# Eight batches turned by DMA within the last recurrent pass, a reordered head, and a bias made by GpSimd

## What was changed

Batches 0 to 7 are finished by the first turn of pass four. They are now transposed in 32x32 blocks by VectorE during the second turn, two batches at a time, written to DRAM and read back in block order by SyncE's queue, and added to X by GpSimd. TensorE turns only batches 8 to 15. GpSimd makes bias_w in four parts during the first turn of pass four, in the space of wT, fc_n and the first weights of the passes; ScalarE's, GpSimd's and VectorE's work on it in the head is removed. In the head, ln_std moves ahead of cube_out(2), and the first split of the normalised rows ahead of the last split of P squared.

```diff
-        H_BANK = (0, 1, 2, 3, 4, 5, 3, 6, 7, 4, 5, 3, 6, 7, 6, 7)
-        H_EARLY = 6
+        H_BANK = {8: 0, 9: 1, 10: 2, 11: 3, 12: 4, 13: 5, 14: 3, 15: 6}
+        H_FIRST, H_EARLY = 8, 4
...
+            @block.sync
+            def _(sp):
+                for k in range(EARLY // 2):
+                    sp.wait_ge(s_et, 2 * k + 2)
+                    if k >= 2:
+                        sp.wait_ge(s_em, 16 * BLOCKS * (k - 1))
+                    sp.dma_start(e_rows[k % 2], e_turned[:].rearrange("p b s x -> p b (s x)")).then_inc(s_el, 16)
+                    sp.wait_ge(s_el, 16 * (k + 1))
+                    if k == 1:
+                        sp.wait_ge(s_mp, STEPS)
+                    if k >= 2:
+                        sp.wait_ge(s_ex, 2 * (k - 1))
+                    for b in range(BLOCKS):
+                        sp.dma_start(e_raw[k % 2][b * STREAM:(b + 1) * STREAM].rearrange("p a s x -> p a (s x)"),
+                                     e_rows[k % 2][:, b].rearrange("(a p) x -> p a x", a=BLOCKS)).then_inc(s_em, 16)
+                sp.wait_ge(s_em, 16 * BLOCKS * (EARLY // 2))
...
+                def early_add(b):
+                    pool.wait_ge(s_em, 16 * BLOCKS * (b // 2 + 1))
+                    xb = X[:, b].rearrange("p t (a j) -> p t a j", a=BLOCKS)
+                    rows_b = e_raw[b // 2 % 2][:, :, b % 2].rearrange("p a (t j) -> p t a j", t=NT)
+                    nc.gpsimd.tensor_tensor(xb, rows_b, xb, ALU.add).then_inc(s_ex, 1)
+
+                def bias_part(part):
+                    if part == 0:
+                        for s in range(2):
+                            pool.wait_ge(s_mm[s], spans[-1].gates0)
+                        pool.wait_ge(s_scaled, KB)
+                        pool.wait_ge(s_p2c, 2)
+                    if part in (1, 3):
+                        pool.wait_ge(s_b, part)
+                    for t in range(NT):
+                        if part == 0:
+                            last = nc.gpsimd.tensor_scalar(bias_w[:, t], R_of[:, 2], p2[:, t:t + 1], None, ALU.mult)
+                        elif part == 1:
+                            last = nc.gpsimd.tensor_tensor(bias_w[:, t], bias_w[:, t], R_of[:, 0], ALU.add)
+                        elif part == 2:
+                            last = nc.gpsimd.tensor_scalar(scaled_R[:, t], R_of[:, 1], p1[:, t:t + 1], None, ALU.mult)
+                        else:
+                            last = nc.gpsimd.tensor_tensor(bias_w[:, t], bias_w[:, t], scaled_R[:, t], ALU.add)
+                    last.then_inc(s_b, 1)
...
                         if w.p == 3:
                             beside_p3(len(w.steps) * i + n)
+                        if w.p == SKIPS and i == 0 and 2 <= n < 6:
+                            bias_part(n - 2)
+                        if w.p == SKIPS and i == 1 and n >= 5:
+                            early_add(n - 5)
+                for b in range(3, EARLY):
+                    early_add(b)
...
-                for b in range(H_EARLY):
-                    if b == 4:
-                        pe.wait_ge(s_cell[1], LAST_CELL)
+                for b in range(H_FIRST, H_FIRST + H_EARLY):
                     h_turn(b)
...
+                        if w.p == SKIPS and i == 1:
+                            for b in EARLY_AT.get(n, ()):
+                                early_blocks(b)
+
+                EARLY_AT = {0: (0,), 1: (1,), 2: (2,), 3: (3,), 4: (4, 5), 5: (6, 7)}
+
+                def early_blocks(b):
...
+                    if b >= 2:
+                        dve.wait_ge(s_el, 16 * (b // 2))
+                    nc.vector.transpose(e_turned[:, :, b % 2].rearrange("p a (t i) -> p a t i", t=NT),
+                                        H[:, b].rearrange("p (t a j) -> p a t j", t=NT, a=BLOCKS)).then_inc(s_et, 1)
...
-                add_x(dve, 0)
                 new_h(*prior(spans[-1], spans[-1].ITERS, 0))
...
-                h_turns(6, 7)
-                for b in (7, 8):
-                    pe.wait_ge(s_pow3, b - 6)
-                    h_turn(b)
+                h_turn(12)
+                h_turn(13)
+                pe.wait_ge(s_hx, 4)
+                h_turn(14)
+                pe.wait_ge(s_pow3, 1)
+                h_turn(15)
                 pe.wait_ge(ln.ready[0], 2)
                 first_rows(0)
                 aggregate(bank[1][:], HN[0], PT).then_inc(s_y, 1)
-                h_turns(9, 14)
                 pe.wait_ge(s_p2lo, NT)
                 aggregate(bank[2][:], HN[0], P2T).then_inc(s_y, 1)
-                h_turns(14, B)
...
+                ln_std(act, ln, 0)
                 cube_out(2)
-                ln_std(act, ln, 0)
...
-                for t in range(NT):
-                    nc.scalar.activation(bias_w[:, t], M_and_R[:, 2, :, 1], ACT.Identity, scale=p2[:, t:t + 1]).then_inc(s_b, 1)
...
                 for u in range(NT):
+                    if u == NT - 1:
+                        ln_split(pool, ln, 0, 0)
                     pool.wait_ge(s_p2hi, u + 1)
                     nc.gpsimd.tensor_tensor(P2T[1][:, u], P2f[:, u], as_f32(P2T[0][:, u]), ALU.subtract).then_inc(s_p2lo, 1)
-                ln_split(pool, ln, 0, 0)
...
-                for t in range(NT):
-                    pool.wait_ge(s_b, t + 1)
-                    nc.gpsimd.tensor_tensor(bias_w[:, t], bias_w[:, t], M_and_R[:, 0, :, 1], ALU.add).then_inc(s_b0, 1)
...
-                add_x(dve, 1)
-                dve.wait_ge(s_hx, 2)
+                dve.wait_ge(s_ex, EARLY)
                 ln_first_stats(dve, ln)
-                add_x(dve, 2)
+                add_xs(8, 9)
                 ln_rstd(dve, ln, 0)
-                add_xs(3, 6)
-                dve.wait_ge(s_hx, 4)
+                add_xs(9, 14)
                 ln_stats(dve, ln, 1)
-                add_xs(6, 9)
+                add_xs(14, B)
                 y_lo_parts(0, 0, range(0, 1))
-                add_xs(9, 14)
                 ln_rstd(dve, ln, 1)
                 y_lo_parts(0, 0, range(1, KB))
-                add_xs(14, B)
-                for t in range(NT):
-                    dve.wait_ge(s_b0, t + 1)
-                    last = nc.vector.scalar_tensor_tensor(out=bias_w[:, t], in0=M_and_R[:, 1, :, 1], scalar=p1[:, t:t + 1],
-                                                          in1=bias_w[:, t], op0=ALU.mult, op1=ALU.add)
-                    if t < 2:
-                        blocks(1, t)
-                last.then_inc(s_b, 1)
+                for t in range(2):
+                    blocks(1, t)
                 y_lo_parts(0, 1, range(KB))
-                dve.wait_ge(s_b, NT + 1)
+                dve.wait_ge(s_b, 4)
```

More of the change, by code:

```diff
@@ L113, in graph_stack_kernel @@
         XN = [sb(top, f"XN{s}", [P, NT, D]) for s in range(2)]
+        XN_at = nc.sbuf_base - 4 * 2 * N
         HN = [sb2(top, f"HN{s}", [P, NT, D]) for s in range(2)]
+        HN_at = nc.sbuf_base - 4 * 4 * N
         def col(name, i=0):
@@ L252, in as_moved @@
             return x.rearrange("p (a t j) -> p t a j", t=NT, a=BLOCKS)
+        bias_at = nc.sbuf_base
         lstm = top.enter_context(ExitStack())
@@ L1174, in graph_stack_kernel @@
             s_hx = sem(c, "l1_x_added")
+            EARLY = B // 2
+            e_turned = nc.alloc_sbuf_tensor_at("early_turned", [P, BLOCKS, 2, P], f32, offset=HN_at)
+            e_raw = [nc.alloc_sbuf_tensor_at(f"early_moved_{n}", [P, BLOCKS, 2, P], f32, offset=at)
+                     for n, at in enumerate((HN_at + 4 * 2 * N, XN_at))]
+            e_rows = [nc.dram_tensor(f"early_rows_{n}", (P, BLOCKS, 2 * P), f32, kind="Internal").ap() for n in range(2)]
+            s_b = sem(c, "bias_parts_ready")
+            bias_w = nc.alloc_sbuf_tensor_at("bias_w", [P, NT, KI, D], f32, offset=bias_at)
+            scaled_R = nc.alloc_sbuf_tensor_at("scaled_R", [P, NT, KI, D], f32, offset=WihT_at + 4 * SKIPS * GATES * D)
+            R_of = C.rearrange("p (o k) c d -> p k o c d", k=KB)[:, :, :, 1]
+            s_et = sem(c, "early_blocks_turned")
+            s_el = sem(c, "early_blocks_in_dram")
+            s_em = sem(c, "early_blocks_moved")
+            s_ex = sem(c, "early_x_added")
             def h_turn(b):
@@ L1181, in add_x @@
             def add_x(dve, b):
-                dve.wait_ge(s_ht, b + 1)
+                dve.wait_ge(s_ht, b - H_FIRST + 1)
                 xb = X[:, b].rearrange("p t f -> p (t f)")
@@ L1402, in turn @@
                             new_cell(w, i, t, s)
+                        if w.p == SKIPS and i == 1:
[3 more added lines that the diff above has]
+                def early_blocks(b):
+                    if b == 0:
+                        for stream in range(2):
+                            dve.wait_ge(s_hf[stream], spans[-1].done(0, SKIPS - 1) + 1)
+                    if b >= 2:
+                        dve.wait_ge(s_el, 16 * (b // 2))
+                    nc.vector.transpose(e_turned[:, :, b % 2].rearrange("p a (t i) -> p a t i", t=NT),
```

(16 more changed lines are left out.)

## What the kernel has to compute

```python
h = relu(layernorm(x)); x = x + L1(h, adj)    # second layer
h = relu(layernorm(x)); x = x + L2(h, adj)    # third layer
# L1: after two graph convolutions, windows of p = 1..4 nodes go through an LSTM
for p in 1..4:
    nw = 512 // p
    last = lstm_last(Wih[p-1], Whh[p-1], bih[p-1], bhh[p-1], windows(h, nw, p))
    h = h.at[:, arange(nw) * p + (p - 1), :].set(last)
# L2: eight Euler steps
h = x @ fc_in_w.T + fc_in_b
for _ in range(8):
    h = h + dt * (alph * 0.5 * (adj @ h - h) + h @ w_eff - h + x0)
```

## Where the time went without the edit

| what | before |
|---|---|
| median of three | 1144.5 us (1144.46 to 1144.81) |
| profiled execution, its time | 1144.85 us |
| profiled execution, its span | 1143.1 us |
| PE busy | 1125.9 us, 98% of the span |
| DVE busy | 671.6 us, 59% |
| ACT busy | 559.0 us, 49% |
| POOL busy | 411.6 us, 36% |
| PE busy in 508.00 to 519.00, the end of the last pass | 11.00 us |
| PE busy in 526.00 to 541.00, within the head | 14.01 us |
| PE busy in 560.00 to 620.00, in the loop | 60.00 us |

### Its profile

The page is one execution under the profiler, slowest core; times in us unless marked ns, Lnnn a source line. Parts: engine busy times, 40 slices in busy tenths (PEclk is TensorE's granted clock), DMA queues, the critical chain, the costliest instruction groups (busy, mean ns, idle before and its releaser), DMA issues.

```text
span 1143.1 us, 15661 instructions
## 1 busy us (share of the span) xinstructions
PE 1125.9 (98%) x5308; PEld 932.2 (82%) x5308; DVE 671.6 (59%) x1522; ACT 559.0 (49%) x1030; POOL 411.6 (36%) x439
## 2 busy tenths in 40 slices
PE   8999999999999999999999999999999999999998
PEld 7784588887877878877888989888888888888887
DVE  5866877764566777778654545545444544544333
ACT  5888755547877666667222223312333514424222
POOL 4773122297848997516620222124210101001000
PEclk8999999999999999999999999999999999999999
DMA  9000000000000000001111101011010020021011
GB/s 348 3 1 0 1 1 0 0 1 1 1 1 1 1 1 1 1 1 37 38 37 38 37 18 37 18 38 33 1 37 16 22 74 33 5 73 37 18 57 38
DMA packets 32330, 31.56 MB, mean 28 GB/s; under 512 B 3089, under 2 KB 26386, under 8 KB 31378
## 3 DMA queue, kind: packets, MB, share of 16 engines
q1 hardware_dynamic: 32130, 30.81, 8.1%
q10 hardware_dynamic: 144, 0.02, 0.0%
HBM read 19.29 MB, written 11.53 MB: 27 GB/s over the span
## 4 chain that ended last, share of the span: by engine, by line
PE 69%; DVE 5%; ACT 2%; issue 0%; POOL 0%; POOLq 0%; DVEq 0%; ACTq 0%
PE bank L56 20%; PE bank L58 20%; PE bank L57 20%; PE bank L1554 3%; PE bank L1556 3%; PE bank L1555 3%; ACT lstm_tanh L1335 1%; DVE H L1377 1%; ACT lstm_gate_g L1330 1%; DVE bank L1369 0%; DVE lstm_cell L1371 0%; DVE bank L1377 0%; DVE lstm_hs_hi L1382 0%; DVE lstm_hs_lo L1384 0%; DVE lstm_cell L1364 0%
## 5 line engine op out<-in xcount | busy, mean ns | idle before, releaser
L191 POOL CAST HN_hi<-XN 128x512 fp32r<-128x512 f32 x62 | 38.0, 613 | 496.5 <-ACT XN L183 367.8
L1330 ACT ACTIVATE bank<-bank,lstm_bias 128x512 f32<-128x512 f32 (+2 forms) x164 | 105.7, 646 | 39.7 <-PE bank L58 38.5
L183 ACT ACTIVATE XN<-X,shift,rstd 128x128 f32<-128x128 f32 (+1 forms) x256 | 105.4, 487 | 5.5 <-DVE shift L175 4.8
L193 POOL TENSOR_TENSOR HN_lo<-XN,HN_hi 128x512 fp32r<-128x512 f32 x62 | 80.4, 1296 | 5.0
L56 PE MATMUL bank<-lstm_x_hi,WihT_hi 128*128 128x512 f32 (+2 forms) x190 | 75.3, 396 | 2.2 <-DVE lstm_hs_lo L1384 1.5
L1213 POOL TENSOR_TENSOR lstm_x_lo<-H,lstm_x_hi 128x512 fp32r<-128x512 f32 (+2 forms) x55 | 75.2, 1366 | 4.5
L58 PE MATMUL bank<-lstm_x_hi,WihT_lo 128*128 128x512 f32 (+2 forms) x190 | 73.2, 385 | 0.0
L57 PE MATMUL bank<-lstm_x_lo,WihT_hi 128*128 128x512 f32 (+2 forms) x190 | 73.0, 384 | 0.0
L2143 DVE SCALAR_TENSOR_TENSOR H_lo<-bank,H_hi 128x512 fp32r<-128x512 f32 x64 | 44.3, 692 | 38.6 <-ACT H_hi L2065 38.1
L1647 ACT ACTIVATE Z_hi<-H 128x512 fp32r<-128x512 f32 x16 | 10.2, 634 | 109.0 <-DVE H L1799 109.0
L1799 DVE TENSOR_TENSOR H<-bank,bias_w 128x384 f32<-128x384 f32 x64 | 35.5, 556 | 47.5 <-PE bank L1556 47.2
(11 more groups left out here) (330 smaller groups left out, 3350.1 us busy)
## 6 DMA issues: line engine op xcount, KB each, us to landing
block_rows<-H SPq DMA_DIRECT2D x14, 256.0 KB, 2.0
H<-block_rows SPq DMA_DIRECT2D x56, 64.0 KB, 2.0
block_rows<-S3T SPq DMA_DIRECT2D x14, 256.0 KB, 2.0
S_moved<-block_rows SPq DMA_DIRECT2D x56, 64.0 KB, 2.0
X<-x_dram SPq DMA_DIRECT2D x3, 1024.0 KB, 10.1
out_dram<-X SPq DMA_DIRECT2D x12, 256.0 KB, 2.3
H<-adj_dram SPq DMA_DIRECT2D x4, 256.0 KB, 4.4
AT_raw<-adjT_dram SPq DMA_DIRECT2D x1, 1024.0 KB, 15.1
```

The costliest lines, as they stand in the source:

```text
L183: last = nc.scalar.activation(XN[s][:, t], X[:, bass.ds(2 * of + s, 1), t].rearrange("p a f -> p (a f)"), ACT.Relu, bias=shift[:, s, t:t + ...
L193: eng.tensor_tensor(HN[s][1][:], XN[s][:], as_f32(HN[s][0][:]), ALU.subtract).then_inc(ln.ready[s], 1)
L1330: nc.scalar.activation(out[:, 0:w.cc(i)], bank[4 * s + g][:, 0:w.cc(i)], ACT.Tanh if g == G_ else ACT.Sigmoid, bias=lstm_bias[:, 4 * (w.p ...
```

## On the chip

The edit hardly moved the run time (-0.24%).

| what | before | after |
|---|---|---|
| median | 1144.66 us (9 runs, 1144.25 to 1146.08) | 1142.23 us (9 runs, 1141.21 to 1143.38) |
| ratio, 95% interval | | 0.9976 [0.9967, 0.9986] |
| profiled execution: time, span | 1144.85, 1143.1 us | 1141.72, 1140.0 us |
| PE busy | 1125.9 us | 1120.8 us |
| POOL busy | 411.6 us | 433.5 us |

The kernel is faster by 2.4 us by the medians, and by a quarter of one per cent by the ratio, whose interval is 1.6 to 3.8 us. The two traces can be cut at four places of TensorE's work that both have: the first product of pass four, the first turn of H behind it, the third product with M in the first group, and the end.

The account below looks back on a forecast made before the run. The tensor engine was taken to bound the kernel: 1144.5 - 4.9 (head) + 1.6 (wait in the last pass) = 1141.2 us, between 1138.8 and 1143.8, with chances of 0.70 for faster, 0.22 same, 0.08 slower.

Parts of the forecast that it names:

- without a gap to the end of the passes: Tensor engine: said to run without a gap to the end of the recurrent passes, and almost so in the next head.
- 32 turns: Head: 32 of the 64 turns of H leave the tensor engine, about 0.11 us each, about 3.5 us saved.
- The wait for the bias: Head: the tensor engine's wait of 1.36 us for the first bias sum should go, counted as 1.4 us gained.
- The wait for the first normalised rows: Head: the wait for these rows was to stay about as long as it was, with no gain counted.
- The price in pass four: First half of the last pass: GpSimd's bias parts and splits, from 444.0, make the tensor engine wait about 1.6 us.
- the sixth split: Last pass, GpSimd: splits of steps three to six end near 472.0; the tensor engine wants the sixth near 470.4.
- a line through 128 and 256 columns: GpSimd's bias multiply in the last pass: 384 columns about 1.17 us by the step from 128 to 256, four 4.7 us.
- a late arrival of the last moved blocks: Before the statistics, where the vector engine waits for all eight sums: 7 us late would give about 1148 us.
- gaps of 0.70 us: Last pass: vector transposes of the moved turns were placed where the vector engine has gaps of 0.7 us.

## Looking back

### Why the prediction was right in its sum and off in two terms

The prediction was 1141.2 us, a gain of 4.9 us in the head less 1.6 us lost in the last pass. Measured were 1142.23 us, 2.4 less than before. In the profiled executions the head gave 5.88 us and the pass took 2.52, which is 3.4 us net; the spans differ by 3.1, and the interval of the ratio, 1.6 to 3.8 us, holds both. The direction, the place of the gain and the place of the loss were right; both sizes were too small, by 1.0 and by 0.9 us. That the net comes so near to the forecast 3.3 us is luck: the two errors cancel. One reading was loose and touches no term: TensorE did not quite run without a gap to the end of the passes, as it waits once in pass four for VectorE, 0.39 us before the change and 0.35 after it.

**What made the kernel faster: 32 turns left TensorE's queue.** The prediction priced a turn at 0.11 us, from 20 in 2.35, and the 32 at 3.5. By the starts of TensorE's instructions they gave 3.63. Nothing else in the head took that time back, as TensorE's waits there became shorter too. With the early rows (batches 0 to 7, turned by VectorE and DMA) and the reordered head alone, and the bias left in the head, the head took 26.90 us and not 31.76, and the kernel ran at 0.9959 [0.9944, 0.9973] of the time before, against 0.9976 [0.9967, 0.9986] for the whole change.

**The wait for the bias.** The prediction took 1.4 us off for the wait before the third product with M. The stretch from the first to the third of these products fell from 4.56 to 3.04 us, 1.52. With the bias move alone the head fell by 1.60 us, and with only the bias put back into the changed kernel's head it rose by 1.02. So the term was right, and worth 1.0 to 1.6 us by what else is in the head.

**The wait for the first normalised rows: missed.** The prediction said that it "stays about as long as it was". It fell from 0.99 to 0.41 us. Undoing the two reorderings of the head made it 0.84, so 0.43 of the 0.58 us are the order: GpSimd no longer splits a last tile of P squared ahead of the rows that TensorE waits for.

**The price in pass four: right mechanism, wrong size.** The prediction let GpSimd begin its bias work at the end of pass three, summed parts and splits to a backlog, and had the sixth split late by 1.6 us. It was 2.5 us, in two waits. Three things make the 0.9 us of difference, each about 0.3. A multiply took 1.244 us and not the 1.17 that a line through 128 and 256 columns gave, so two parts of four took 4.92 us each and not 4.7. That line was drawn through multiplies by one constant; the trace before had multiplies by a column of scalars, as the bias needs them, of 0.605 us at 128 columns and 1.568 at 512, which give 1.25 at 384. GpSimd began 0.33 us after TensorE's first product of the pass, not with it. And TensorE wanted the sixth split 26.27 us into the pass (470.25 less 443.98 before the change) and not 26.4, and lost some 0.16 more in starting again behind the wait.

The wait of 1.15 us for the fifth split, which the prediction doesn't have, is a part of the 2.5 us and nothing on top: GpSimd worked from 444.60 to the end of the sixth split at 472.89 without a wait, so TensorE could not have had that split sooner if it had not waited for the fifth.

That it is the order of GpSimd's queue, and not GpSimd's work as such, is shown by the run with the same bias sums cut into eight halves, one behind each of eight splits: both waits were gone, pass four took 75.8 us instead of 77.7, and the kernel 1138.88 us, 0.9941 [0.9924, 0.9957] of the time before. These 2 us of the pass are what the change left behind. In the Trainium skill, PSUM — Partial Sum Buffer, section Engine vs sequencer instructions, the queues of ScalarE, VectorE and GpSimd are "strict FIFO"; the traces agree, as the sixth split, which began at 446.91 before the change, began at 470.17 after it, right behind four sums that took 3.93 us.

On the multiply, the Trainium skill, GPSIMD Engine Reference, section 4.1 Engine selection, has a one-input operation near line rate and two-input ones about twice as slow as on VectorE. On sums these traces agree: one of 512 columns took 1.29 us on GpSimd, and VectorE's addition of H to X, of the same size with H in PSUM, 0.68. On the multiply they differ: the one-input multiply of 384 columns by a column of scalars took 1.24 us, the two-input sum of the same size 1.01 to 1.03. The measurement decides.

**What did not happen.** The strongest way to a slower time was a late arrival of the last moved blocks, as VectorE waits for all eight sums. The last two of them began at 521.22 and took 2.53 us, so they ended at 523.75; VectorE began the statistics at 525.28, right behind its last product of H. In the timeline of POOL and of DVE after:

```profile
521.22 2.53 POOL L1236 TENSOR_TENSOR X<-early_moved,X 128x512 f32<-128x512 f32 x2 [2.85 <-DMA early_moved<-early_rows]
...
524.36 1.08 DVE L1439 TENSOR_TENSOR H<-bank,lstm_tanh 128x512 f32<-128x512 f32 x1 [0.70 <-ACT lstm_tanh L1397]
525.28 1.61 DVE L154 BATCH_NORM_STATS2 stats<-X 128x6 f32<-128x128 f32 x8
```

1.5 us were to spare. VectorE's own transposes of the first four batches fitted into its gaps of 0.70 us, as forecast:

```profile
496.16 0.70 DVE L1477 STREAM_TRANSPOSE early_turned<-H 128x512 f32<-128x512 f32 x1
496.94 0.70 DVE L1439 TENSOR_TENSOR bank<-bank,lstm_tanh 128x512 f32<-128x512 f32 x1
```

The last four went two at a time, 1.29 us for a pair, which is more than the gap. VectorE's next gap, for ScalarE, fell from 0.62 to 0.22 us, and TensorE did not wait.

**The main cause, outright.** TensorE has 32 transposes (3.6 us) and one bias wait (1.5 us) less, and a shorter wait for the first rows (0.6 us), which with a last 0.15 us takes 5.9 us from the head; GpSimd's bias parts, put whole between the splits of the last pass, take 2.5 us back. What is left is 2.4 us by the medians.

### What to carry to other kernels

Work that is moved to an idle engine is paid where that engine feeds the busy one: sum its backlog to every deadline, as the largest lateness is the loss, and count from when its inputs and its space are free. Price an instruction from a row of the same form: a multiply by a constant and one by a column of scalars are two rows. An engine that runs ahead has slack per step, for GpSimd before the change about 2.7 us of 5.5; here the bias sums cost no wait in pieces of 2.0 to 2.5 us, one to a step, and 2.5 us in pieces of 4 to 5 us. When one change has two halves, run each alone: here the early rows with the new order gave nearly all of the gain, and the bias move, as it was built, cost more than it gave.

### What the runs showed of the hardware that was not expected

TensorE's pace in one and the same stretch differed by 2% between profiles. From the last wait of pass four to the first turn of H it took 30.99 us before the change, after it, and with the head's order undone, and 31.57 us with the bias sums in halves, with the bias left in the head, and with the bias moved alone. The ends of that stretch after the change, and with the bias sums in halves, in the timeline of PE:

```profile
491.01 0.47 PE L56 MATMUL bank<-lstm_x_first_hi,WihT_hi 128*128 128x512 f32 x1 [0.35 <-DVE lstm_hs_lo L1446]
...
522.00 1.91 PE L1194 MATMUL bank<-ident,H 128*128 128x128 f32 x16
```

```profile
487.42 0.47 PE L56 MATMUL bank<-lstm_x_first_hi,WihT_hi 128*128 128x512 f32 x1 [0.34 <-DVE lstm_hs_lo L1447]
...
518.99 1.91 PE L1194 MATMUL bank<-ident,H 128*128 128x128 f32 x16
```

Twelve products of 512 columns took 2.75 us in the one and 2.80 in the other, evenly over the whole stretch, with a granted clock of 1.00, which is 2.4 GHz, in both. What sets it stays open: each kernel has one profile here, and the pace follows neither the bias nor the early rows. It is 0.6 us, and part of why a change of 2 us is seen better in stretches of a trace than in its span.
